# Two attend steps back to back at every second unit, in an attention kernel with eight images

## What was changed

At every second unit TensorE does `attend` of the two units before it, one right behind the other; the units between have no `attend`. The last two units of an image are attended behind the loop. Four slots of `prob` stay. Where a table of unit numbers rests on the end of a half, it is moved: the drain of the second half by one unit, reciprocals by one, mixing by two, first projections of the next image by one.

```diff
--- before.py
+++ after.py
@@ -47,14 +47,14 @@
 
 QK = ((0, 0), (0, 1), (1, 0), (1, 1))
 SECOND_QUAD_AT = dict(zip((0, 2, 4, 7), QK))
-FIRST_QUAD_AT = dict(zip((2 * UNITS + 1, 2 * UNITS + 3, 2 * UNITS + 5, 2 * UNITS + 10), QK))
-DRAIN_AT = {NT + 1: 0, 0: 1}
-RECIP_AT = {UNITS + 10: (0, 0), 2 * UNITS + 1: (0, 1), 3 * UNITS + 10: (1, 0)}
+FIRST_QUAD_AT = dict(zip((2 * UNITS + 2, 2 * UNITS + 4, 2 * UNITS + 6, 2 * UNITS + 10), QK))
+DRAIN_AT = {NT + 1: 0, 1: 1}
+RECIP_AT = {UNITS + 10: (0, 0), 2 * UNITS + 2: (0, 1), 3 * UNITS + 10: (1, 0)}
 RECIPS = 4
 RECIP = HALF // RECIPS
 MIX_AT = {n + RECIPS: half for n, half in RECIP_AT.items()}
-MIX_HI_AT = {2 * UNITS - 1: (0, 0), 2 * UNITS + 6: (0, 1)}
-MIX_LO_AT = {2 * UNITS: (0, 0), 2 * UNITS + 7: (0, 1)}
+MIX_HI_AT = {2 * UNITS - 1: (0, 0), 2 * UNITS + 8: (0, 1)}
+MIX_LO_AT = {2 * UNITS: (0, 0), 2 * UNITS + 9: (0, 1)}
 UNFOLD_ROWS_AT = {0: 0, UNITS: 1}
 UNFOLD_COLUMNS_AT = {NT: 0, UNITS + 1: 1}
 
@@ -898,8 +898,9 @@
                         for r in ROWS[pair][u][:-1]:
                             row_scores(to[0], to[1] + r // NT, r % NT)
                     scores(b, pair, u)
-                    if u:
-                        attend(b, pair, u - 1, ahead)
+                    if u % 2 == 0 and n:
+                        for last in (n - 2, n - 1):
+                            attend(b, *divmod(last, UNITS), ahead)
                     if pair + 1 < PAIRS or ahead:
                         to = next_pair(b, pair)
                         if u == TURN_AT:
@@ -925,8 +926,8 @@
                             project_qk(b + 1, 0, *FIRST_QUAD_AT[n])
                     if with_post:
                         post(b - 1, n)
-                    if u == UNITS - 1:
-                        attend(b, pair, u, ahead)
+                for last in (ALL_UNITS - 2, ALL_UNITS - 1):
+                    attend(b, *divmod(last, UNITS), ahead)
 
             def mean(b, ln, half):
                 if ln == 0:
```

## The computation

```python
def _L0_conv_ref(x, qkv_w, qkv_b, proj_w, proj_b, alpha):     # x: 8, 256, 32, 32; 8 heads, hd 32, N 1024
    qkv = jnp.einsum('bchw,oc->bohw', x, qkv_w) + qkv_b[None, :, None, None]
    q, k, v = jnp.split(qkv, 3, axis=1)
    q, k, v = (to_heads(q), to_heads(k), to_heads(v))
    attn = jax.nn.softmax(jnp.einsum('bnd,bmd->bnm', q, k) / jnp.sqrt(jnp.float32(hd)), axis=-1)
    attn_out = jnp.einsum('bnm,bmd->bnd', attn, v)
    ...
    for _ in range(K_STEPS):
        v_diff = jnp.einsum('nm,bmd->bnd', L_hat, v_diff)
    ...
    out = alpha * attn_out + (1.0 - alpha) * v_diff
    ...
    return jnp.einsum('bchw,oc->bohw', out, proj_w) + proj_b[None, :, None, None]

x = x + _L0_conv_ref(_gn(x), ...)
t = _to_tokens(x)
t = t + _L1_attn_ref(_ln_t(t), ...)      # window of 7 tokens
t = t + _L1_ffn_ref(_ln_t(t), ...)       # eight experts, softmax gate
```

## Baseline

| | |
|---|---|
| time, median of 3 runs | 3247.25 us (3242.01 to 3251.05) |
| the profiled execution: its span | 3248.4 us |
| PE (TensorE matmul) busy | 2970.8 us, 91% |
| DVE (VectorE) busy | 1991.4 us, 61% |
| ACT (ScalarE) busy | 1558.4 us, 48% |
| POOL (GpSimd) busy | 487.4 us, 15% |
| mean of one `row_max` (L1288), 1024 of them | 684 ns |
| mean of one exponential (L1113), 1024 of them | 597 ns |

### One profiled run, no edit

How to read it: one execution, slowest core, us unless ns; L and a number is a source line. 1 busy time by engine, 2 the same in 40 slices (tenths; PEclk the granted TensorE clock), 3 DMA queues, 4 the chain that set the end, 5 groups by cost and what they waited for, 6 DMA issues and landing times. The chain is left out here.

```text
span 3248.4 us, 44365 instructions
## 1 busy us (share of the span) xinstructions
PE 2970.8 (91%) x15220; PEld 1936.7 (60%) x15220; DVE 1991.4 (61%) x3412; ACT 1558.4 (48%) x2804; POOL 487.4 (15%) x338
## 2 busy tenths in 40 slices
PE   4889999999998998998998997679999999999998
PEld 3435445445455445455544543548888888888887
DVE  4666665665665665666576563426666666666665
ACT  1444554554553554554554453315555555555554
POOL 3221122222222221221221101310000000000000
PEclk9999999999999999999999998759999999999999
DMA  3111013012012013003103003110010001000100
GB/s 101 33 40 46 20 40 86 20 40 86 20 40 86 20 24 102 20 20 98 27 20 90 21 20 91 52 53 14 9 37 32 6 32 39 6 32 6 39 19 13
DMA packets 38170, 130.37 MB, mean 40 GB/s; under 512 B 5704, under 2 KB 14032, under 8 KB 32720
## 3 DMA queue, kind: packets, MB, share of 16 engines
q1 hardware_dynamic: 33760, 112.06, 12.6%
q0 software_dynamic: 4208, 15.73, 1.9%
HBM read 43.89 MB, written 33.55 MB: 24 GB/s over the span
## 5 line engine op out<-in xcount | busy, mean ns | idle before, releaser
L1288 DVE TENSOR_REDUCE row_max<-bank 128x1 f32<-128x512 f32 x1024 | 657.6, 684 | 411.1 <-PE bank L820 409.4
L1113 ACT ACTIVATE prob<-bank 128x512 f32<-128x512 f32 x1024 | 556.1, 597 | 439.0 <-PE bank L871 436.2
L850 PE MATMUL bank<-prob,v 128*32 128x512 f32 x2048 | 548.5, 614 | 10.3 <-DVE gmean L1262 8.1
L850 PE MATMUL bank<-prob,ones 128*32 128x512 f32 x2048 | 548.6, 615 | 0.0
L820 PE MATMUL bank<-stack 96*128 96x512 f32 x1024 | 407.0, 465 | 77.6 <-DVE row_max L1288 38.5
L820 PEld LDWEIGHTS bank<-stack 96*128 96x128 f32 x1024 | 165.3, 192 | 440.2 <-issue 210.7
L871 PE MATMUL bank<-stack 112*128 112x512 f32 x1024 | 381.4, 451 | 7.5 <-ACT prob L1113 6.2
L1757 ACT ACTIVATE z<-z,norm_shift,norm_scale 128x512 f32<-128x512 f32 x256 | 199.1, 778 | 258.9 <-DVE h_lo L1801 258.9
L1788 DVE TENSOR_TENSOR h_lo<-z,h_hi 128x512 fp32r<-128x512 f32 x256 | 176.6, 690 | 225.8 <-ACT h_hi L1748 225.6
L1746 ACT ACTIVATE z<-z,norm_shift,norm_scale 128x512 f32<-128x512 f32 x256 | 198.9, 777 | 224.9 <-DVE h_lo L1788 166.4
L1797 DVE TENSOR_TENSOR z<-z,gate 128x512 f32<-128x512 f32 x256 | 177.3, 693 | 116.9 <-ACT z L1757 116.9
(11 more groups left out here) (202 smaller groups left out, 4917.6 us busy)
## 6 DMA issues: line engine op xcount, KB each, us to landing
stack<-qk_parts SPq DMA_DIRECT2D x192, 256.0 KB, 5.0
xin<-x SPq DMA_DIRECT2D x8, 1024.0 KB, 4.9
x<-x SPq DMA_DIRECT2D x8, 1024.0 KB, 9.8
tokens_after_attention<-x SPq DMA_DIRECT2D x8, 1024.0 KB, 4.5
tokens_normed<-xn_padded SPq DMA_DIRECT2D x8, 1024.0 KB, 8.6
x_normed<-tokens_normed SPq DMA_DIRECT2D x8, 1024.0 KB, 4.8
tokens<-tokens_after_attention SPq DMA_DIRECT2D x8, 1024.0 KB, 4.8
out<-tokens POOLq DMA_DIRECT2D x16, 512.0 KB, 3.2
```

The source lines that it names most:

```text
L850: last = pe.matmul(O[half][col:col + HD, :], ones[:, 0:HD] if i else v[:, t, h * HD:(h + 1) * HD], prob[:, u % 4, ab, :], start=t == 0, st ...
L1113: act.activation(prob[:, u % 4, ab, :], T[ab].tile[:, :], ACT.Exp, scale=HEAD_SCALE)\
L1288: dve.tensor_reduce(mx[:, h % 2, t, half:half + 1], M[half].tile[:, :], AXX, ALU.max)\
```

## Forecast, written ahead of the run

The prediction took TensorE to bound the attention phase, so its own time per unit and new waits in its queue count. Its sum was 3247 - 23 + 15 = 3239 us, with a range of 3205 to 3288 us.

## Timing with the edit

Run time went up by 2.7%.

The changed kernel takes 3334.1 us (3327.0 to 3338.2), the kernel before 3245.2 us: 89 us more, a ratio of 1.0266 with a 95% interval of 1.0243 to 1.0289. It is slower, and outside the predicted range.

A forecast was written before the change was run, and what follows sets the result against it.

The forecast's parts named there:

- What bounds the kernel: Attention phase: TensorE sets the pace, hardly waiting between units for exponentials or row maxima; ScalarE waits 2.55 us for scores.
- The gain: Two attends together pay the extra 0.09 us of leaving narrow matmuls once, not twice; 256 pairs, about 23 us less.
- The new waits: Short units without an attend: a mean new TensorE wait of about 0.06 us in each of 256, 15 us more.
- The clock: TensorE's granted clock: the prediction gave it no term and no size.
- The moved tables: Moved drains, reciprocals and mixing: claimed not to be on the path, with no time in the sum.
- The way to the other side: Short units leave exponentials and row maxima too little time; TensorE waits 0.25 us in each of 256, 64 us; 3288 us.

## Looking back

### Why the prediction was wrong

The main cause is the units that were left without an attend, the short ones. Their other work, above all the row tiles, now meets VectorE and ScalarE too early; TensorE waits, and behind some of these waits it runs at half clock. With the same delay and the same moved tables, but one attend in each unit, the kernel took 3232.6 us against 3334.1 us with pairs. With row maxima over half the columns, in the kernels with pairs and without, the distance between the two fell from 89 to 24 us.

- **What bounds the kernel: right.** TensorE sets the pace of the attention phase: before the change it was busy for 91% of the span. What was not seen is that the attends were also the time in which the other engines caught up.
- **The gain: right, somewhat small.** The prediction took 23 us, as the way out of the narrow attend matmuls is paid once for two attends. In the place read, two attends in a row take 1.86 us against 2 x 0.99 us, an estimate of about 31 us for the 256 pairs.
- **The new waits: this step failed.** The prediction took a mean new wait of 0.06 us for each of 256 short units, 15 us in all. The kernel lost 89 us in spite of a gain of about 31 us, so waits and clock cost about 120 us. The prediction checked one unit for the exponentials and found that they just fit; TensorE's idle time for them stayed small, 6.2 us before and 12.9 us after, but such rows, which the prediction went by, count only time in which no matmul runs, and the weight loads of the scores waited for them 95 times in place of 26 (41.9 us in place of 17.7). It named the two reductions of 684 ns for a row tile but did not work out what a tile meets that follows the one before after only two matmuls: 1.09 us in the queue instead of 0.56. With most row tiles moved to the units with two attends, and no work taken away, the changed kernel falls to 3289.8 us.
- **The clock: left out.** The prediction counted a wait once. The mean clock went from 0.961 to 0.943, some 127 us more at half clock and up to 63 us of time. That the order is wait first, then clock, is shown in one place: seven matmuls put into a wait of 2.36 us held the clock at 1.00 there and made the kernel 14 us faster. It does not follow each wait: the kernel before kept the full clock through a stretch in which TensorE was busy for 2.08 of 3.40 us. The Trainium skill, "TensorE: Matmul & The Clock Gate", section "A second HAM failure mode: psum-queue depth-cycling", tells of a kernel that idles briefly between matmul groups while it cycles through PSUM banks, and whose clock swings between the two levels for it; this trace agrees in one place read, with row tiles that wait for their two banks and the clock at 0.51 right behind.
- **The moved tables: not shown alone.** The prediction put the moved drains, reciprocals and mixing off the path, at nothing. Together with the later attend, which was not tried without them, they gain 16 us (3232.6 against 3248.4 us on the same chip).
- **The way to the other side** was named rightly: exponentials and row maxima without enough time, 0.25 us in each of 256 short units, 64 us, and 3288 us. It was too cheap by 46 us. Of the 120 us up to 63 us are the clock, which it held no price for; the 57 us left at the least are 0.22 us for a short unit, near its 0.25 us.

How the loss splits exactly stays open. Shorter row maxima shrink it by about 65 us, and with GpSimd's fold of the next image's rows held back until VectorE had written the shift rows, which the scores read, the changed kernel was 21 us faster, the clock behind each included. These two need not add up: shorter maxima free VectorE for its other work too, and the fold was not held back in the kernel before, where TensorE never stood idle for the shift rows. The longer waits for the stack's transfers do not come from the pairs, as they are 30.5 us with one attend in each unit and 31.2 us with pairs. The exponentials were not tried alone; with pairs and shorter row maxima the weight loads of the scores waited 53.2 us for them, so they may hold part of the 24 us that remain.

### What to carry to other kernels

Work that stands between two uses of a bank is cover, even when it seems only to be in the way; before it is moved or bundled, work out for each unit that loses it how long the bank's reader takes and what is left in between. After a change of order read the mean granted clock beside the waits: in this kernel some short waits cost their own time and then about half of what TensorE could do in the stretch behind them. Here, with attends delayed, one in each unit gave a gain where two at every second gave a loss.

### What the runs showed of the hardware

- TensorE's clock fell to half after a stretch in which it was busy for 2.42 of 3.50 us, its longest idle time there 0.82 us. In the kernel before it stayed full through and behind a stretch with 2.08 of 3.40 us and an idle time of 1.49 us that began just ahead of it.
- Adding 1.9 us of useless matmuls at the same place in each image, in six of the eight ahead of a wait of 2.36 us, made the kernel 14 us faster (3334.1 to 3320.2 us).
- A write of shift rows by VectorE, from two inputs in SBUF, took 1.22 us in the median and 3.42 us when GpSimd began a fold of two instructions in the same moment. The first of them took 2.35 us, and the second, which began while the write was running, 3.36 us (DVE and POOL of after):

```profile
680.81 3.42 DVE L1311 TENSOR_TENSOR stack<-shift_parts,tile_mask 16x1024 fp32r<-16x1024 f32 x1
```

```profile
680.80 2.35 POOL L651 TENSOR_TENSOR y_folded_or_parities<-xin 128x1024 f32<-128x1024 f32 x1
```

```profile
683.10 3.36 POOL L651 TENSOR_TENSOR y_folded_or_parities<-xin 128x1024 f32<-128x1024 f32 x1
```

The write ends 1.08 us behind the first fold instruction, and the second is longer by 1.01 us: they take turns. With the fold held back until the write was done, the longest write took 1.35 us and the longest fold instruction 2.39 us. The Trainium skill, "SBUF — State Buffer", section "SBUF: two separate sides", says that a VectorE instruction with two inputs in SBUF and a GpSimd instruction that reads SBUF share a pair of ports, which the one that starts first holds for its whole length; the trace agrees.
